# Three steps of a spectral network: the MLP's products in one stretch, and mix 1 ahead of mix 2

## The chip, the cores and the metric

The kernel runs on one core of a Trainium2 chip. The metric is the device time of one execution in microseconds (us), the median of three runs. The engines are called by the profile's names: PE (TensorE), DVE (VectorE), ACT (ScalarE), POOL (GpSimd), SP (SyncE, which issues most DMAs here). L1671 is line 1671 of the kernel's file.

## What is computed

The input is four images of 64 channels and 128 x 128 positions in float32. Four layers follow each other: a box-filter convolution (L0), a spectral block (L1), and two more box-filter convolutions (L2, L3). The change touches L1 alone, which goes four times over every image:

```python
xf = rfft2(layernorm(x))                     # over height and width, per channel
o1 = relu(complex product of xf with w1, + b1)
o2 = complex product of o1 with w2, + b2
o2 = o2 * ((abs(o2.real) > 0.01) | (abs(o2.imag) > 0.01))
x  = x + irfft2(o2)
x  = x + gelu(layernorm(x) @ mw1 + mb1) @ mw2 + mb2      # 64 -> 256 -> 64 channels
```

## The kernel before

L1 is one function, `afno_layers`. Four images times four rounds make 16 runs, numbered n = 0 to 15. The program of each engine is written as a loop over periods n = -2 to 16 and, in each, over 16 steps q = 0 to 15; a step has four slots s = 0 to 3. Semaphores alone order the engines among each other; each engine works through its own program strictly in the order in which the steps and slots issue it.

In period n two things go on side by side. **The MLP of run n** takes one block of 8 image rows per step (block Q = 16n + q). On PE a block needs: `turn` (four transposes, L1734), the first and the second *up* product (`mlp_up`, L1714, two matmuls of 64 rows side by side each), *down* (`mlp_down`, L1725, 128 rows by 64 columns), and `turn_back` (L1740). ACT does `operand` (copies the turned block, L1545), a GELU after each up product (L1539; both up products write the same PSUM tile `wide`, so the next up product waits for the GELU of the one before) and `mlp_delta` (adds the bias to the down product, L1552). DVE adds the turned-back block to the image (`residual`, L1428), and *down* of a block waits for the residual of the block before, since both use the PSUM bank `result`. POOL scales the rows of a block two steps ahead (`normalise`, L1270).

**The spectral half of run n + 1** is dealt to the slots by `parts`. Steps 4 and 5 have the forward transform along the width (16 groups, L1660). From the last slot of step 5 to the second slot of step 10 there is one `spectrum` part a slot, t = 0 to 18, over 17 chunks of the spectrum. In part t PE does mix 2 of chunk t-2 (L1671), mix 1 of chunk t-1 (L1680) and the transform along the height of chunk t (L1689), in this order. ACT evicts mix 1 with a ReLU into the buffer `o1` (L1519) and the transform into `xf` (L1526). `o1` is one buffer, so this ReLU waits for mix 2 of the chunk before. DVE adds the bias to mix 2 (L1397), which uses one PSUM bank, so mix 2 of a chunk waits for the addition of the chunk before; then come the masks of the chunk before that (L1414, L1417), and POOL multiplies (`masked`, L1312). Step 11 has the backward transform (16 groups, four a slot, L1704), which starts when all chunks are masked; DVE and ACT evict its groups in turn (L1422, L1531), four PSUM banks in a ring. Steps 12 and 13 hold four of the eight `inverse` parts (L1642, L1646), and the other four come in steps 0, 1 (slot 3 each) and 4 of the next period; DVE adds each to the image in three instructions (L1366, L1367, L1371; every second part waits first for the image rows that SP has reloaded from DRAM), ACT copies half of it (`odd`, L1495), POOL subtracts it (L1258).

**Statistics.** The layer norms need sums per position: ACT squares a strip of 16 rows (`square`, L1573), DVE sums the strip and its squares (`sum_up`, L1445 and L1447), and a chain of twelve small DVE instructions turns the sums of a set into inverse roots (`root`, L985 to L1005). The chain runs whole in steps 1 and 14, and in two halves in steps 5 and 6 and in step 9 (slots 2 and 3). POOL's `next_y` (L1282), `fold` (L1293, L1295) and `normalise` follow from it. In runs whose image changes next (`fresh`) ACT also copies strips to a stage (`fill_stage`, L1584).

PE's order in a step is: first up product of block Q (`mlp_up(Q, 0)`), part 0, `turn_back(Q - 2)`, `turn(Q + 1)` (in step 11 these two before part 0), part 1, `mlp_up(Q, 1)`, part 2, `mlp_down(Q - 1)`, part 3. The queue of SP issues spills, stage stores and reloads in the order of the steps; a reload waits for the spill of the same rows and for `next_y` (L1179).

Of the kernel before, what the change touches and what calls it, by code (L numbers as in the profile page):

```python
# [32 lines left out]
P = 128  # L33
# [855 lines left out]
FORWARD_SLOT, SPECTRUM_SLOT, BACKWARD_SLOT = 19, 23, 44  # L889
NEXT_SLOTS = (48, 49, 51, 53)  # L890
# [119 lines left out]
def afno_layers(nc, const, w, src, dst, kept, early, s_early, s_early_par, s_last):  # L1010
# [6 lines left out]
    with ExitStack() as ctx:  # L1017
# [134 lines left out]
        with nc.Block() as block:  # L1152
# [183 lines left out]
            def _(dve):  # L1336
# [93 lines left out]
                def sum_up(r, kind, u):  # L1430
                    if kind == 1:
                        n, k = divmod(r + 1, SETS)
                        dve.wait_ge((s_x, s_x_up)[u], INVERSES * n + 2 * k + 2)
                        row = strip_row(k, u)
                        strip = x[:, row:row + SH]
                    else:
                        n, k = divmod(r + 7, SETS)
                        n -= 2
                        if fresh(n):
# [3 lines left out]
                        strip = strip_of(n, k, u)  # L1443
                    i = squares_before(r, kind, u)
                    V.tensor_reduce(stat[:, 0, r % SETS, kind - 1, u * SH:(u + 1) * SH], strip, AX.X, ALU.add)  # L1445
                    dve.wait_ge(s_sq, i + 1)
                    V.tensor_reduce(stat[:, 1, r % SETS, kind - 1, u * SH:(u + 1) * SH], squares_of(r, kind, u), AX.X, ALU.add  # L1447
                                    ).then_inc(s_sq_read, 1)
# [15 lines left out]
                for n, q in periods():  # L1464
                    Q, r = BLOCKS * n + q, SETS * n + q // 4
                    if (n, q) == (-2, 0):
                        scale_weights()
                    if (n, q) == (-2, 10):
                        fold_weights()
                    parts(n, q, 0, inverse, forward, spectrum, backward)  # L1470
                    if 0 <= Q - 2 < BLOCKS * RUNS:
                        residual(Q - 2)
                    if q == 14 and FIRST_ROOT <= r < END_ROOT:
                        root(r, range(ROOT_STEPS))
                    for s in range(1, 4):
                        parts(n, q, s, inverse, forward, spectrum, backward)
                        if s == (3 if q == 5 or q % 4 == 3 and fresh(n) else 1):
                            for strip in (strips_at(n, 12)[1:] if q == 13 else []) + strips_at(n, q)[:1]:
                                sum_up(*strip)
                        if FIRST_ROOT <= r < END_ROOT:  # L1480
                            if q == 1 and s == 1:
                                root(r, range(ROOT_STEPS))
                            if (q, s) in ((5, 3), (9, 2)):
                                root(r, range(ROOT_STEPS // 2))
                            if (q, s) in ((6, 1), (9, 3)):
                                root(r, range(ROOT_STEPS // 2, ROOT_STEPS))

            @block.scalar
            def _(act):
                A = nc.scalar.activation  # L1490
                count = [0]
# [13 lines left out]
                def spectrum(n, t):  # L1505
                    before, l = N_CHUNK * n, layer_of(n)
                    j = t - 1
                    if 0 <= j < N_CHUNK:
                        cols = chunk(j) * P
                        if j == 0:  # L1510
                            act.wait_ge(s_wready, l + 1)
                        act.wait_ge(s_mix1, before + j + 1)
                        if j >= 1:
                            act.wait_ge(s_mix2, before + j)
                        first = 0
                        if j == 1:
                            A(o1[:, 0:1], bank[2][:, 0:1], ACT.Relu, bias=mix1_b0[:, l:l + 1])
                            first = 1
                        A(o1[:, first:cols], bank[2][:, first:cols], ACT.Relu, bias=mix1_b[:, l:l + 1]  # L1519
                          ).then_inc(s_o1, 1)  # L1520
# [66 lines left out]
                for n, q in periods():  # L1587
                    Q = BLOCKS * n + q
                    mlp = 0 <= Q < BLOCKS * RUNS
                    if mlp:  # L1590
                        gelu(Q, 0)
                    parts(n, q, 0, inverse, forward, spectrum, backward)
                    if 0 <= Q + 1 < BLOCKS * RUNS:
                        operand(Q + 1)
# [4 lines left out]
                    if mlp:  # L1599
# [10 lines left out]
                    if 0 <= Q - 1 < BLOCKS * RUNS:  # L1610
# [11 lines left out]
            def _(pe):  # L1622
# [40 lines left out]
                def spectrum(n, t):  # L1663
                    before, l = N_CHUNK * n, layer_of(n)
                    j = t - 2
                    if 0 <= j < N_CHUNK:
                        pe.wait_ge(s_o1, before + j + 1)
                        if j >= 1:
                            pe.wait_ge(s_o2, before + j)
                        for k in range(chunk(j)):  # L1670
                            mm = M(bank[3][:, k * P:(k + 1) * P], o1[:, k * P:(k + 1) * P], mix2[:, l],  # L1671
                                   start=True, stop=True)
                        mm.then_inc(s_mix2, 1)
# [7 lines left out]
                    if t < N_CHUNK:  # L1681
# [9 lines left out]
                        mm.then_inc(s_fh, 1)  # L1691
                    if t == 8:
# [50 lines left out]
                for n, q in periods():  # L1743
                    Q = BLOCKS * n + q
                    mlp = 0 <= Q < BLOCKS * RUNS
                    if mlp:
                        mlp_up(Q, 0)
                    if q != BACKWARD_SLOT // 4:
                        parts(n, q, 0, inverse, forward, spectrum, backward)
# [4 lines left out]
                    if q == BACKWARD_SLOT // 4:  # L1754
                        parts(n, q, 0, inverse, forward, spectrum, backward)
                    parts(n, q, 1, inverse, forward, spectrum, backward)
                    if mlp:
                        mlp_up(Q, 1)
                    parts(n, q, 2, inverse, forward, spectrum, backward)
                    if 0 <= Q - 1 < BLOCKS * RUNS:  # L1760
                        mlp_down(Q - 1)
                    parts(n, q, 3, inverse, forward, spectrum, backward)
# [69 lines left out]
```

## Time and profile before

| | us |
|---|---|
| median of three runs | 3581.84 |
| lowest, highest | 3580.26, 3582.43 |
| the profiled execution | 3576.51 |
| its span in the trace | 3574.7 |

In the 40 slices of the span the granted clock of PE is at full speed through the whole of L1's MLP. A line of a timeline gives the start in us from the span's start, the length in us, engine, line, operation, tiles, the number of records merged into it, and in brackets the engine's idle time before it with what ended it. One float32 matmul leaves two records. PE's records overlap at their ends, so the cost of a block on PE is best read from its start to the start of the next.

### The profile page before, as it was taken

The numbers are of one execution on the slowest core, as the hardware profiler recorded it, in microseconds if no ns is written. First come the engines' busy times: TensorE is split into PE (matmuls) and PEld (weight loads), VectorE is DVE, ScalarE is ACT, GpSimd is POOL, SyncE is SP. The second block draws the span as 40 slices with busy tenths as digits, with TensorE's granted clock in tenths as the row PEclk, the third lists the DMA queues.
The fourth block names the chain that finished last, engine by engine and source line by source line (L and its number), as shares of the span: only waits on it lengthen the run. The fifth ranks groups of instructions, "written<-read, shape, count | busy, mean of one in ns | idle before, by whom it ended". The sixth has DMA issues, their size and how long they took to land. (4 is left out here: it accounts for less than half of the span.)

```text
span 3574.7 us, 52777 instructions
## 1 busy us (share of the span) xinstructions
PE 3260.3 (91%) x18285; PEld 1965.9 (55%) x18285; DVE 2413.1 (68%) x4148; ACT 2210.3 (62%) x3477; POOL 1648.1 (46%) x1389
## 2 busy tenths in 40 slices
PE   6946699999999999998999999999999999979689
PEld 2735364647464646464646464646464646334257
DVE  4956676767676676666666767676767665636677
ACT  3954466666666666667666666666656565646468
POOL 4445545464645454545454545555454543210242
PEclk7968899999999999999999999999999999989889
DMA  9850001010101010313120101111111111356898
GB/s 326 273 183 24 30 31 65 31 65 31 65 30 65 30 65 30 118 48 142 48 89 31 65 30 65 36 65 41 55 42 54 42 54 42 138 193 188 265 301 239
DMA packets 250280, 334.08 MB, mean 93 GB/s; under 512 B 22305, under 2 KB 195617, under 8 KB 242609
## 3 DMA queue, kind: packets, MB, share of 16 engines
q1 hardware_dynamic: 241664, 315.29, 26.0%
q0 software_dynamic: 7904, 15.57, 1.6%
q8 instruction: 144, 2.36, 0.3%
q14 instruction: 104, 0.84, 0.1%
q10 hardware_dynamic: 464, 0.02, 0.0%
HBM read 188.06 MB, written 142.74 MB: 93 GB/s over the span
## 5 line engine op out<-in xcount | busy, mean ns | idle before, releaser
L1539 ACT ACTIVATE images<-a_wide,a_up_b 128x1024 f32<-128x1024 f32 x512 | 569.4, 1112 | 187.9 <-PE a_wide L1714 186.5
L1714 PE MATMUL a_wide<-images 64*128 64x512 f32 x2048 | 579.7, 641 | 37.1 <-ACT images L1539 36.4
L1312 POOL TENSOR_TENSOR images<-a_o,a_mag 128x256 f32<-128x256 f32 (+1 forms) x512 | 360.8, 731 | 401.7 <-DVE a_mag L1417 401.7
L1725 PE MATMUL a_result<-images 128*64 128x512 f32 x2048 | 495.9, 604 | 31.9 <-DVE images L1428 31.7
L1270 POOL TENSOR_TENSOR images<-images,a_stat 128x512 f32<-128x512 f32 x256 | 268.2, 1049 | 520.4 <-DVEq L1462 503.3
L1397 DVE TENSOR_TENSOR a_o<-a_bank,a_mix_b 128x512 f32<-128x512 f32 (+1 forms) x272 | 181.1, 666 | 266.8 <-PE a_bank L1671 260.8
L1689 PEld LDWEIGHTS a_bank<-a_dft_h,a_g 128*128 128x128 f32 x2080 | 272.4, 191 | 129.0 <-issue 129.0
L1671 PEld LDWEIGHTS a_bank<-a_mix,a_o 128*128 128x128 f32 x2080 | 252.8, 191 | 149.7 <-issue 130.9
L1519 ACT ACTIVATE a_o<-a_bank,a_mix_b 128x512 f32<-128x512 f32 (+2 forms) x272 | 181.7, 668 | 202.9 <-PE a_bank L1680 202.9
L1671 PE MATMUL a_bank<-a_mix,a_o 128*128 128x128 f32 x2080 | 298.0, 285 | 5.4 <-DVE a_o L1397 3.2
L1725 PEld LDWEIGHTS a_result<-images 128*64 128x64 f32 x2048 | 128.0, 136 | 313.5 <-issue 290.5
L1447 DVE TENSOR_REDUCE a_stat<-a_sq 128x16 f32<-128x1024 f32 x240 | 290.3, 1210 | 9.4 <-ACT a_sq L1573 8.3
L1258 POOL TENSOR_TENSOR images<-images,a_odd 128x512 f32<-128x512 f32 (+1 forms) x128 | 161.6, 1262 | 288.4 <-DVE images L1367 279.4
L1660 PE MATMUL a_bank<-dft_w,images 128*128 128x128 f32 x2048 | 246.6, 279 | 48.1 <-POOL images L1295 46.1
L1552 ACT ACTIVATE images<-a_result,a_down_b 128x512 f32<-128x512 f32 x256 | 175.8, 687 | 185.4 <-PE a_result L1725 185.1
L1714 PEld LDWEIGHTS a_wide<-images 64*128 64x128 f32 x2048 | 157.3, 185 | 238.9 <-issue 202.6
L1445 DVE TENSOR_REDUCE a_stat<-images 128x16 f32<-128x1024 f32 x232 | 281.3, 1212 | 4.8
L1660 PEld LDWEIGHTS a_bank<-dft_w,images 128*128 128x128 f32 x2048 | 236.0, 193 | 83.7 <-POOL images L1295 46.1
L1428 DVE TENSOR_TENSOR images<-a_result,images 128x512 f32<-128x512 f32 x256 | 175.3, 685 | 156.0 <-PE a_result L1740 155.9
L1689 PE MATMUL a_bank<-a_dft_h,a_g 128*128 128x128 f32 x2080 | 277.3, 275 | 1.8 <-DVE a_g L1390 1.8
L1680 PE MATMUL a_bank<-a_xf,a_mix_fold 128*128 128x512 f32 (+1 forms) x544 | 270.0, 578 | 0.8 <-ACT a_xf L1526 0.8
L1573 ACT ACTIVATE a_sq<-images 128x1024 f32<-128x1024 f32 x216 | 227.5, 1053 | 66.5 <-DVE a_stat L1447 42.8
(203 smaller groups left out, 6064.3 us busy)
## 6 DMA issues: line engine op xcount, KB each, us to landing
rows<-images SPq DMA_DIRECT2D x112, 512.0 KB, 2.8
images<-rows SPq DMA_DIRECT2D x105, 512.0 KB, 4.2
box_xc<-in_x SPq DMA_DIRECT2D x16, 1024.0 KB, 16.3
box_x<-in_x SPq DMA_DIRECT2D x64, 256.0 KB, 4.4
turned<-box_o SPq DMA_DIRECT2D x64, 256.0 KB, 3.5
images<-turned SPq DMA_DIRECT2D x16, 1024.0 KB, 12.3
planes<-box_work SPq DMA_DIRECT2D x64, 256.0 KB, 3.3
box_xc<-planes SPq DMA_DIRECT2D x16, 1024.0 KB, 19.3
```

The costliest lines, as they stand in the source:

```text
L1270: G.tensor_tensor(rows(y2[:, i % 2]), x[:, row:row + HB], r[:, :, None].broadcast_to([P, HB, C]), ALU.mult).then_inc(s_y2, 1)
L1312: ins = G.tensor_tensor(y[n % 2][:, :, to].rearrange("p c k -> p k c"), o2[:, j % 3, lo:4, r], mask[:, lo:4], ALU.mult)
L1445: V.tensor_reduce(stat[:, 0, r % SETS, kind - 1, u * SH:(u + 1) * SH], strip, AX.X, ALU.add)
L1447: V.tensor_reduce(stat[:, 1, r % SETS, kind - 1, u * SH:(u + 1) * SH], squares_of(r, kind, u), AX.X, ALU.add).then_inc(s_sq_read, 1)
L1539: A(hidden[:, i % 2, j], wide[:], ACT.Gelu, bias=up_b2[:, l, j:j + 1]).then_inc(s_hid, 1)
L1573: A(squares_of(r, kind, u), strip, ACT.Square).then_inc(s_sq, 1)
L1660: mm = M(bank[i % 4][:, c * P:(c + 1) * P], y[n % 2][:, 4 * i + c, :], dft_w[:], start=True, stop=True)
L1671: mm = M(bank[3][:, k * P:(k + 1) * P], o1[:, k * P:(k + 1) * P], mix2[:, l], start=True, stop=True)
L1680: M(bank[2][:, 0:cols], mix1_fold[:, l], xf[:, 0:cols], start=True, stop=True).then_inc(s_mix1, 1)
L1689: mm = M(bank[0][:, k * P:(k + 1) * P], g[:, first_kw(t) + k].rearrange("p r c -> p (r c)"), dft_h[:], start=True, stop=True)
L1714: mm = M(wide[:, half * BANK:(half + 1) * BANK], up_fold[cs, l, j * P:(j + 1) * P], yc[cs, i % 2], start=True, stop=True)
L1725: mm = M(result[half * C:(half + 1) * C, :], down[:, l, j, :], hidden[:, i % 2, j, half * BANK:(half + 1) * BANK], start=j == 0, stop=j == ...
```

## The change

`CLOSED = (0, 1, 11)` names three steps. In these PE does `turn_back` and `turn` first, then all parts of the step, then the second up product, the down product and the next block's first up product in one stretch. The other steps keep their order. (The next block's first up product now stands at the end of the step instead of the beginning of the next one, which is the same place in PE's program.) The other engines follow: in the three steps ACT does `operand` before the parts, and the second GELU and `mlp_delta` after all of them; DVE does `residual` first, and sums the strip and its squares in two different slots, the root of step 1 one slot later. Independently of the steps, in the `spectrum` part PE does mix 2 after mix 1 and the transform, in all slots, and ACT's ReLU has two homes, `o1` for even chunks and the inverse's buffer `odd` for odd ones, so that it waits for mix 2 of two chunks before.

```diff
+CLOSED = (0, 1, 11)
...
+        def o1_of(j):
+            return odd[:].rearrange("p h c -> p (h c)") if j % 2 else o1[:]
...
 # DVE
+                    if q in CLOSED and 0 <= Q - 2 < BLOCKS * RUNS:
+                        residual(Q - 2)
                     parts(n, q, 0, inverse, forward, spectrum, backward)
-                    if 0 <= Q - 2 < BLOCKS * RUNS:
+                    if q not in CLOSED and 0 <= Q - 2 < BLOCKS * RUNS:
                         residual(Q - 2)
...
+                    late = (2 if q in CLOSED else 3) if q == 5 or q % 4 == 3 and fresh(n) else 1
                     for s in range(1, 4):
                         parts(n, q, s, inverse, forward, spectrum, backward)
+                        if s == late:
+                            for strip in strips:
+                                sum_up(*strip, 0)
+                                if q not in CLOSED:
+                                    sum_up(*strip, 1)
+                        if s == late + 1 and q in CLOSED:
+                            for strip in strips:
+                                sum_up(*strip, 1)
                         if FIRST_ROOT <= r < END_ROOT:
-                            if q == 1 and s == 1:
+                            if q == 1 and s == (2 if q in CLOSED else 1):
                                 root(r, range(ROOT_STEPS))
...
 # ACT
                 def inverse(n, j):
+                    if j == 0:
+                        act.wait_ge(s_mix2, N_CHUNK * (n + 1) - 1)
...
                         act.wait_ge(s_mix1, before + j + 1)
-                        if j >= 1:
-                            act.wait_ge(s_mix2, before + j)
+                        if before + j >= 2:
+                            act.wait_ge(s_mix2, before + j - 1)
+                        if j == 1 and n:
+                            act.wait_ge(s_x_up, INVERSES * n)
...
                         gelu(Q, 0)
+                    if q in CLOSED and 0 <= Q + 1 < BLOCKS * RUNS:
+                        operand(Q + 1)
                     parts(n, q, 0, inverse, forward, spectrum, backward)
...
                     parts(n, q, 3, inverse, forward, spectrum, backward)
+                    if q in CLOSED and 0 <= Q < BLOCKS * RUNS:
+                        gelu(Q, 1)
...
+                    if q in CLOSED and 0 <= Q - 1 < BLOCKS * RUNS:
+                        mlp_delta(Q - 1)
...
 # PE
                 def spectrum(n, t):
                     before, l = N_CHUNK * n, layer_of(n)
-                    j = t - 2
-                    if 0 <= j < N_CHUNK:
-                        ...
-                        for k in range(chunk(j)):
-                            mm = M(bank[3][:, k * P:(k + 1) * P], o1[:, k * P:(k + 1) * P], mix2[:, l],
-                        mm.then_inc(s_mix2, 1)
                     j = t - 1
...
                         mm.then_inc(s_fh, 1)
+                    j = t - 2
+                    if 0 <= j < N_CHUNK:
+                        pe.wait_ge(s_o1, before + j + 1)
+                        if j >= 1:
+                            pe.wait_ge(s_o2, before + j)
+                        for k in range(chunk(j)):
+                            mm = M(bank[3][:, k * P:(k + 1) * P], o1_of(j)[:, k * P:(k + 1) * P], mix2[:, l],
+                                   start=True, stop=True)
+                        mm.then_inc(s_mix2, 1)
...
+                for n, q in periods():
+                    Q = BLOCKS * n + q
+                    turns_first = q in CLOSED or q == BACKWARD_SLOT // 4
+                    if turns_first:
+                        turns(Q)
+                    parts(n, q, 0, inverse, forward, spectrum, backward)
+                    if not turns_first:
+                        turns(Q)
+                    for s in range(1, 4):
+                        parts(n, q, s, inverse, forward, spectrum, backward)
+                        if s == (3 if q in CLOSED else 1) and 0 <= Q < BLOCKS * RUNS:
+                            mlp_up(Q, 1)
+                        if s == (3 if q in CLOSED else 2) and 0 <= Q - 1 < BLOCKS * RUNS:
+                            mlp_down(Q - 1)
+                    if 0 <= Q + 1 < BLOCKS * RUNS:
+                        mlp_up(Q + 1, 0)
```

(`turns(Q)` is `turn_back(Q - 2)` and `turn(Q + 1)`.)

## Rows read from the trace of the kernel before

**Rows 1.** The page's busy times of the engines.

```profile
PE 3260.3 (91%) x18285; PEld 1965.9 (55%) x18285; DVE 2413.1 (68%) x4148; ACT 2210.3 (62%) x3477; POOL 1648.1 (46%) x1389
```

**Rows 2.** Window of step 9, period 3: length, busy of five engines, clock, DMA.

```profile
1048.65:1064.67 16.02, 16.02 (x98) 10.85 (x96) 12.40 (x24) 9.60 (x13) 6.69 (x10) 1.00 0.09 34
```

**Rows 3.** Timeline of PE, steps 0 to 2 and 9 to 11 of period 3.

```profile
946.25 0.60 PE L1734 MATMUL a_turned<-ident,images 128*128 128x128 f32 x4
947.12 1.13 PE L1714 MATMUL a_wide<-images 64*128 64x512 f32 x4 [0.27 <-ACT images L1539]
948.18 1.94 PE L1725 MATMUL a_result<-images 128*64 128x512 f32 x8
950.05 1.12 PE L1642 MATMUL a_bank<-a_g,a_idft_e 128*128 128x512 f32 x2
...
951.97 1.13 PE L1714 MATMUL a_wide<-images 64*128 64x512 f32 x4
...
963.95 1.94 PE L1725 MATMUL a_result<-images 128*64 128x512 f32 x8 [1.14 <-DVE images L1428]
...
1060.78 1.16 PE L1671 MATMUL a_bank<-a_mix,a_o 128*128 128x128 f32 x8
...
1063.62 1.13 PE L1714 MATMUL a_wide<-images 64*128 64x512 f32 x4
...
1067.47 1.16 PE L1671 MATMUL a_bank<-a_mix,a_o 128*128 128x128 f32 x8
...
1073.04 0.60 PE L1734 MATMUL a_turned<-ident,images 128*128 128x128 f32 x4
1073.48 7.35 PE L1704 MATMUL a_bank<-a_dft_hi,images 128*128 128x128 f32 x64
1080.76 1.13 PE L1714 MATMUL a_wide<-images 64*128 64x512 f32 x4
1081.82 3.84 PE L1704 MATMUL a_bank<-a_dft_hi,images 128*128 128x128 f32 x32
1085.59 1.94 PE L1725 MATMUL a_result<-images 128*64 128x512 f32 x8
```

**Rows 4.** Timeline of DVE, steps 0 to 2 of period 3.

```profile
952.17 0.69 DVE L1366 TENSOR_TENSOR images<-a_bank,images 128x512 f32<-128x512 f32 x1 [2.49 <-PE a_bank L1646]
...
957.19 1.09 DVE L985 SCALAR_TENSOR_TENSOR a_stat<-a_stat 128x64 f32<-128x64 f32 x1
958.31 0.23 DVE L987 SCALAR_TENSOR_TENSOR a_stat<-a_stat 128x64 f32<-128x64 f32 x1
...
963.12 0.68 DVE L1428 TENSOR_TENSOR images<-a_result,images 128x512 f32<-128x512 f32 x1
```

**Rows 5.** Timeline of POOL, step 1 of period 3.

```profile
957.15 1.05 POOL L1270 TENSOR_TENSOR images<-images,a_stat 128x512 f32<-128x512 f32 x1
```

**Rows 6.** SP's issue of reloads around step 0, and the issues' time to landing.

```profile
943.47 4.15 SPq L1183 DMA_DIRECT2D images<-rows  x2
...
images<-rows SPq DMA_DIRECT2D x2, 512.0 KB, 3.5
```

**Rows 7.** Timeline of DVE, steps 9 and 10 of period 3.

```profile
1061.97 0.69 DVE L1397 TENSOR_TENSOR a_o<-a_bank,a_mix_b 128x512 f32<-128x512 f32 x1 [0.81 <-PE a_bank L1671]
...
1063.51 0.22 DVE L997 TENSOR_TENSOR a_stat<-a_stat 128x64 f32<-128x64 f32 x1
1063.76 0.72 DVE L999 SCALAR_TENSOR_TENSOR a_stat<-a_stat 128x64 f32<-128x64 f32 x1
...
1066.16 0.69 DVE L1397 TENSOR_TENSOR a_o<-a_bank,a_mix_b 128x512 f32<-128x512 f32 x1 [0.21 <-DVE a_stat L1005]
```

**Rows 8.** Timeline of PE, step 10 of period -1, the first spectrum.

```profile
365.43 1.13 PE L1671 MATMUL a_bank<-a_mix,a_o 128*128 128x128 f32 x8 [2.06 <-DVE a_o L1397]
```

**Rows 9.** Timeline of POOL, step 10 of period 3.

```profile
1069.24 1.05 POOL L1270 TENSOR_TENSOR images<-images,a_stat 128x512 f32<-128x512 f32 x1
1070.51 2.86 POOL L1312 TENSOR_TENSOR images<-a_o,a_mag 128x256 f32<-128x256 f32 x4 [0.23 <-DVE a_mag L1417]
```

More of the change, by code:

```diff
@@ L1438, in sum_up @@
                         n -= 2
-                        if fresh(n):
+                        strip = strip_of(n, k, u)
+                    to = stat[:, part, r % SETS, kind - 1, u * SH:(u + 1) * SH]
+                    if part == 0:
+                        if kind == 1:
+                            dve.wait_ge((s_x, s_x_up)[u], INVERSES * n + 2 * k + 2)
+                        elif fresh(n):
                             dve.wait_ge(s_stage, 2 * (SETS * fresh_count(n) + k) + u + 1)
@@ L1512, in spectrum @@
                         act.wait_ge(s_mix1, before + j + 1)
-                        if j >= 1:
-                            act.wait_ge(s_mix2, before + j)
+                        if before + j >= 2:
+                            act.wait_ge(s_mix2, before + j - 1)
+                        if j == 1 and n:
+                            act.wait_ge(s_x_up, INVERSES * n)
                         first = 0
                         if j == 1:
-                            A(o1[:, 0:1], bank[2][:, 0:1], ACT.Relu, bias=mix1_b0[:, l:l + 1])
+                            A(o1_of(j)[:, 0:1], bank[2][:, 0:1], ACT.Relu, bias=mix1_b0[:, l:l + 1])
                             first = 1
-                        A(o1[:, first:cols], bank[2][:, first:cols], ACT.Relu, bias=mix1_b[:, l:l + 1]
+                        A(o1_of(j)[:, first:cols], bank[2][:, first:cols], ACT.Relu, bias=mix1_b[:, l:l + 1]
                           ).then_inc(s_o1, 1)
@@ L1588, in _ @@
                     Q = BLOCKS * n + q
-                    mlp = 0 <= Q < BLOCKS * RUNS
-                    if mlp:
+                    if 0 <= Q < BLOCKS * RUNS:
                         gelu(Q, 0)
+                    if q in CLOSED and 0 <= Q + 1 < BLOCKS * RUNS:
+                        operand(Q + 1)
                     parts(n, q, 0, inverse, forward, spectrum, backward)
-                    if 0 <= Q + 1 < BLOCKS * RUNS:
+                    if q not in CLOSED and 0 <= Q + 1 < BLOCKS * RUNS:
                         operand(Q + 1)
@@ L1598, in _ @@
                     parts(n, q, 1, inverse, forward, spectrum, backward)
-                    if mlp:
+                    if q not in CLOSED and 0 <= Q < BLOCKS * RUNS:
                         gelu(Q, 1)
@@ L1609, in _ @@
                     parts(n, q, 2, inverse, forward, spectrum, backward)
-                    if 0 <= Q - 1 < BLOCKS * RUNS:
+                    if q not in CLOSED and 0 <= Q - 1 < BLOCKS * RUNS:
                         mlp_delta(Q - 1)
                     parts(n, q, 3, inverse, forward, spectrum, backward)
+                    if q in CLOSED and 0 <= Q < BLOCKS * RUNS:
+                        gelu(Q, 1)
                     if q == 12:
@@ L1741, in turn_back, with turns @@
                     mm.then_inc(s_back, 1)
[L1743 to L1749, printed above, removed]
+                def turns(Q):
                     if 0 <= Q - 2 < BLOCKS * RUNS:
@@ L1753, in _ @@
                         turn(Q + 1)
[L1754 to L1762, printed above, removed]
+                for n, q in periods():
[14 more added lines that the diff above has]
+                        mlp_up(Q + 1, 0)
         clear(nc, sems)
```

21 lines of the change are left out of this document (6 added, 15 removed).

## The prediction

> **What bounds the kernel now.** I read the page's busy times, then windows of single steps, then the four engines' timelines through the steps that the diff names, in run 3. TensorE (PE) is busy for 91% of the span [rows 1]. Step 9, a spectrum step, is 16.02 us long, PE is busy for all of it, and its granted clock is 1.00, the level of 2.4 GHz [rows 2]. So in the spectrum PE waits for nobody, and an earlier mix 1 or a freer activation buffer has no wait there to remove. PE does wait in the short steps: the second up product starts 0.87 us after the turn where four transposes need 0.44 (1073.48 less the turn at 1073.04), and the gap is ended by ACT's GELU [rows 3]; in step 2 the down product waits 1.14 us for VectorE's (DVE's) residual, which ends at 963.80 and lets it go 0.15 us later [rows 3, 4].
>
> **Steps 0 to 2.** The inverse moves from behind the down product to between the turn and the second up product, so the GELU has time under it: 0.87 - 0.44 = 0.43 us less in step 0, and as much in step 1, whose order is the same. Everything in the sum hangs on who is late next, and in step 2 that is DVE: the residual is queued behind sums, root and the inverse's additions of step 1. What holds this chain is the root's first step, L985: 1.09 us long, ending at 958.28, 0.08 after POOL's normalise ends at 958.20 [rows 4, 5]; the next step takes 0.23, so L985 was held up by some 0.87. POOL gets to that normalise through its own part of the inverse and a fold, which start from DVE's additions; from the first addition at 952.17 to the end of normalise it is 958.20 - 952.17 = 6.03 us. After the change PE's inverse of step 0 ends some 3.5 us sooner (turn 946.25 + 0.44 + 1.92 = 948.61, against 951.97), but the additions also wait for the reload. The second reload of the pair is issued at 943.47 + 4.15 - 0.32 = 947.30 and takes 3.5 to land: 950.8 [rows 6]. So the additions start at about 950.9 and not 952.17, normalise ends at 950.9 + 6.03 = 956.93, L985 just behind it, and the residual and the down product of step 2 come 1.27 us sooner, less than 0.1 for the extra wait on the load: **1.2 us per run**. PE itself is 2 x 0.43 = 0.86 ahead there, against a wait of 1.14, and would be at the down product 0.3 us before DVE lets it go, so DVE sets the gain. The sums of step 1 are no obstacle: they stand behind a residual that stood behind the inverse's additions, and these are now early. Bounds: 0.43 (only step 0's own shift comes through) and 1.3. Of the 16 runs I count 12; runs 0, 7 and 8, whose step 0 carries a stage copy on ACT, I take at nothing (ends 0 and 1.2), and run 15, with no spectrum beside it, at PE's own 0.86. 12 x 1.2 + 0.9 = **-15.3 us**.
>
> **Step 11.** Sixteen backward groups now stand as 8, 4 and 4 between products. Eight take 1080.76 - 1073.48 = 7.28 us with a product at one end; four take 1085.59 - 1081.82 = 3.77 with one at both [rows 3]. With g for a group and e for an edge, 8g + e = 7.28 and 4g + 2e = 3.77: g = 0.90, e = 0.09. In one stretch of sixteen four edges go: 0.35 us, in the 15 runs that have both (0 to 14): **-5.3 us**. The evictions behind it cost nothing as long as DVE and ACT, which take every second group each, stay within the four banks that PE has ahead; the sums, cut in two, stand between them, and one that held an eviction up for longer than three groups would make PE wait for the rest. The Trainium skill, TensorEngine Tiling (Array Packing), Key Properties, says that a change of tiling mode drains TensorE; up (64x128) and down (128x64) are two modes, so the stretch would still pay inside, and counted by changes (five become three) step 11 would give 0.18 a run, and the sum be +7.6 us. The rows charge the edge beside full-array work, and an up product costs 1.06 before a down product (947.12 to 948.18) as before a backward group (1080.76 to 1081.82), so I keep 0.35.
>
> **The spectrum's end, steps 9 to 11.** This is the term with the other sign. Mix 2 now comes after mix 1 and the transform of its slot. PE's total stays, but mix 2 of chunk 14, which started at 1060.78 as the first block of its slot, becomes the last, just ahead of the up product at 1063.62: a block that ends its slot ends within 0.1 us of the next product's start, so at about 1063.70 and not at 1060.78 + 1.16 = 1061.94: its results reach DVE 1.76 us later [rows 3]. In most slots DVE has idle time for that. Not here: behind this addition (L1397 at 1061.97) stand its masks and the second half of a root, and the next addition, chunk 15, starts at 1066.16, 0.21 us behind the root's end at 1065.95 [rows 7]. So chunk 15 moves by the whole 1.76, to 1067.92, and ends at 1068.61; mix 2 of chunk 16 waits for it (one PSUM bank) and starts 0.15 later at 1068.76, not 1067.47: **PE stands still for 1.29 us**, with up, down and next up of step 10 behind it. The trace has this very wait once, in the first spectrum: 2.06 us on L1397 before the last mix 2 [rows 8]. Then the tail: the first backward group starts at 1073.48, 0.11 after POOL's last masked product (1070.51 + 2.86 = 1073.37), so there is no slack either [rows 3, 9]. POOL's normalise moves by 1.76 with the masks before it, and had 0.22 us of idle behind it (1069.24 + 1.05 to 1070.51): the four masked products start at least 1.54 later, at most 1.77. I take 1.6 for the whole delay, ends 1.29 (POOL hides its part) and 1.77. The first spectrum, though it has no MLP beside it, I price like the others (ends 0 and 1.77), so it meets 16 spectra: 16 x 1.6 = **+25.6 us**. Nothing gives it back: steps 12 to 15 start from PE's inverses and shift as a whole.
>
> **Edits at nothing.** SP's queue and POOL's program are not touched. The two activation buffers' new waits (for the inverse's last reader and for mix 2 of two chunks ago) lie a slot or more behind work long done. Moving the deltas and GELUs later on ACT in the three steps puts them where step 2 has them today, and there no transpose waits for them; if ACT were late, the turn-back of the next step would be.
>
> **Sum.** 25.6 - 15.3 - 5.3 = +5.0 us. The profiled execution is 3576.51 us by its own clock (span 3574.7), 5.3 under the median of the three runs shown, and would become 3581.5; carried to the median 3581.84, **3586.8 us**, 0.14% more. A measurement of this kernel can tell about 0.2%, 7.2 us, from no change, so this is a forecast of no measurable change made of two large terms.
>
> **Rivals.** *Faster: the root gets out of POOL's way.* The second half of the root takes 1065.95 - 1063.51 = 2.44 us for six steps; the first takes 0.22, but the second, which runs beside POOL's masked products, 0.72 [rows 7], and the third is like it. If the later order lets them run alone, about 0.9 comes off the chain, and the tail costs 0.4 a run: 6.4 - 20.6 = -14.2, 3567.6 us. Against it: POOL's masked products follow the same masks as the root does, so both shift together. With the tail wholly hidden it would be -20.6, 3561.2.
>
> *Slower: steps 0 to 2 don't pay.* Place: L985 in step 1. The additions now run as soon as the reload lands, and POOL's normalise and the root come to the same moment, 956.9. If the load lands a little later, or POOL's fold runs longer, the root is held as long as today and only the 0.43 of step 0 comes through: 25.6 - 5.3 - 12 x 0.43 - 0.9 = +14.2, 3596.0 us. It decides at the point where normalise ends after 958. The Trainium skill, SBUF — State Buffer, Terms, makes the hold-up a rule: VectorE and GpSimd share a port pair under a lock held for a full instruction, and the loser waits it out. L985 above agrees.
>
> *The change does not do what it says*: mix 1 ahead buys nothing, as said; that is in the forecast.
>
> **How the numbers follow.** Forecast 0.46, faster rival 0.26, slower rival 0.28. The forecast's own bounds (loss 20.6 to 28.3, gains 11.3 to 25.3) give 3577 to 3599 and reach past +7.2 in a fifth of its cases. So faster 0.26, within 0.2% 0.38, slower 0.36. The range takes in both rivals with their bounds, but not the wholly hidden tail: 3564 to 3599.
>
> **What would show it.** Right: a wait of PE before the last mix 2 of a spectrum (L1671) on L1397, over 1 us in every run; the first backward group behind POOL's masked product; no wait on ACT between turn and second up in steps 0 and 1; L985 in step 1 still held by normalise but ending some 1.2 us nearer to the step's start; step 11 shorter by 0.35. Wrong: no PE idle in step 10 (then the tail was hidden and the kernel is faster), or step 2's wait for the residual grown by as much as steps 0 and 1 shrank.

## The result, and the profile after

The changed kernel takes 3587.96 us (median of 22 runs, 3584.02 to 3590.65) against 3580.28 (22 runs, 3578.04 to 3582.43): a ratio of 1.0022, 95% interval 1.0015 to 1.0028, or 7.7 us more. The forecast was 3586.8, within a range of 3564 to 3599, so it held; what follows asks whether it held for its reasons, since it was the difference of two terms several times as large.

PE is busy as long as before (3260.3 us in [rows 1]), in a profiled span of 3585.3 us. The page's busy times after:

```profile
PE 3259.9 (91%) x18285; PEld 1966.9 (55%) x18285; DVE 2406.2 (67%) x4148; ACT 2198.2 (61%) x3477; POOL 1648.8 (46%) x1389
```

So PE does the same work and stands still longer. To see where, I cut each period at the first PE product of every step and compared the steps. Run 3, steps 0, 1, 2, 10 and 11, first the kernel before, then the changed one (columns: window, its length, busy time of PE, PE's weight loads, DVE, ACT and POOL with instructions, PE's granted clock, DMA share, GB/s):

```profile
945.76:953.02 7.26, 6.99 (x30) 2.65 (x28) 3.88 (x5) 4.85 (x6) 2.47 (x2) 1.00 0.33 106
953.02:960.30 7.28, 7.00 (x30) 2.65 (x29) 6.87 (x14) 4.95 (x6) 4.59 (x3) 1.00 0.19 75
960.30:966.88 6.58, 5.16 (x27) 2.06 (x25) 5.51 (x9) 4.37 (x5) 4.26 (x3) 1.00 0.00 0
...
1064.67:1072.55 7.88, 7.88 (x45) 4.19 (x43) 6.02 (x13) 4.20 (x5) 4.88 (x7) 1.00 0.00 0
1072.55:1092.28 19.73, 19.73 (x154) 16.46 (x152) 8.38 (x11) 9.02 (x13) 12.10 (x7) 1.00 0.23 81
```

```profile
947.56:954.29 6.73, 6.73 (x31) 2.60 (x29) 4.63 (x6) 4.97 (x6) 2.66 (x3) 1.00 0.36 115
954.29:961.02 6.73, 6.73 (x31) 2.60 (x29) 5.99 (x14) 4.95 (x6) 4.42 (x3) 1.00 0.20 79
961.02:967.39 6.37, 5.15 (x27) 2.06 (x25) 5.30 (x9) 4.36 (x5) 4.25 (x3) 1.00 0.01 3
...
1065.29:1074.41 9.12, 7.93 (x45) 4.22 (x43) 7.94 (x17) 4.13 (x5) 5.38 (x8) 1.00 0.00 0
1074.41:1094.25 19.84, 19.57 (x154) 16.31 (x152) 8.41 (x11) 9.14 (x13) 12.62 (x7) 1.00 0.25 80
```

Steps 0 to 2 fall from 21.12 to 19.83 us. Step 10 grows by 1.24 with PE idle for 1.19 of its 9.12, and step 11 grows by 0.11 although PE is busy for 0.16 less there. PE's timeline through these places says what it waits for, answering to [rows 3] (start, length, engine, line, instruction, tiles, and in brackets the idle time before it and what ended it):

```profile
948.49 1.02 PE L1667 MATMUL a_bank<-a_g,a_idft_e 128*128 128x512 f32 x2
...
950.30 1.13 PE L1739 MATMUL a_wide<-images 64*128 64x512 f32 x4
951.36 1.94 PE L1750 MATMUL a_result<-images 128*64 128x512 f32 x8
953.23 1.13 PE L1739 MATMUL a_wide<-images 64*128 64x512 f32 x4
...
964.46 1.94 PE L1750 MATMUL a_result<-images 128*64 128x512 f32 x8 [0.94 <-DVE images L1433]
...
1069.36 1.13 PE L1714 MATMUL a_bank<-a_mix,a_o 128*128 128x128 f32 x8 [1.19 <-DVE a_o L1402]
...
1075.78 14.56 PE L1729 MATMUL a_bank<-a_dft_hi,images 128*128 128x128 f32 x128 [0.28 <-POOL images L1317]
```

The closed steps have no wait inside; step 2's down product still waits for the residual, 0.94 us after 1.14. Mix 2 of chunk 16 (L1714) waits 1.19 us for the addition of chunk 15, where nothing waited before, and the sixteen backward groups, now in one stretch, wait for POOL's masked product. DVE and POOL there, the lines of [rows 7] and [rows 9]:

```profile
1064.34 0.69 DVE L1402 TENSOR_TENSOR a_o<-a_bank,a_mix_b 128x512 f32<-128x512 f32 x1 [0.82 <-PE a_bank L1714]
...
1066.12 0.72 DVE L1000 SCALAR_TENSOR_TENSOR a_stat<-a_stat 128x64 f32<-128x64 f32 x1
1066.88 0.66 DVE L1002 SCALAR_TENSOR_TENSOR a_stat<-a_stat 128x64 f32<-128x64 f32 x1
...
1068.53 0.69 DVE L1402 TENSOR_TENSOR a_o<-a_bank,a_mix_b 128x512 f32<-128x512 f32 x1 [0.21 <-DVE a_stat L1006]
...
1071.97 0.82 DVE L1422 TENSOR_SCALAR a_mag<-a_mag 128x256 f32<-128x256 f32 x1
```

```profile
1066.04 1.42 POOL L1317 TENSOR_TENSOR images<-a_o,a_mag 128x256 f32<-128x256 f32 x2 [3.29 <-DVE a_mag L1422]
...
1071.61 1.04 POOL L1275 TENSOR_TENSOR images<-images,a_stat 128x512 f32<-128x512 f32 x1
1072.87 2.85 POOL L1317 TENSOR_TENSOR images<-a_o,a_mag 128x256 f32<-128x256 f32 x4 [0.23 <-DVE a_mag L1422]
```

From step 9's start (1048.65 before, 1049.26 after) the addition of chunk 15 begins 19.27 us in and not 17.51: 1.76 later. POOL's last four products begin 1.75 later.

Two places were not foreseen. In runs 7 and 8, step 2 grows instead of shrinking. Its window in run 7, before and after, and PE's rows there after:

```profile
1671.21:1676.70 5.49, 5.15 (x26) 2.06 (x25) 4.63 (x6) 4.36 (x5) 4.25 (x3) 1.00 0.22 91
```

```profile
1672.26:1681.32 9.06, 6.80 (x27) 2.34 (x25) 6.20 (x13) 4.36 (x5) 5.90 (x4) 0.81 0.37 149
```

```profile
1676.75 2.81 PE L1750 MATMUL a_result<-images 128*64 128x512 f32 x8 [1.98 <-DVE images L1433]
1679.49 1.90 PE L1739 MATMUL a_wide<-images 64*128 64x512 f32 x4
```

PE waits 1.98 us for the residual, and the two products behind the wait take 2.81 and 1.90 us where they take 1.94 and 1.13 elsewhere: the granted clock of the step is 0.81, so part of it ran at the level of 1.2 GHz. In run 8 step 2 does the same, but step 4 gives 1.28 us of it back: before, PE waits 1.06 us there for POOL's normalise, and now that it comes late it doesn't. And in the first spectrum, PE waits 2.07 and 2.91 us (answering to [rows 8]; before, the two waits were 1.18 and 2.06):

```profile
362.34 1.13 PE L1714 MATMUL a_bank<-a_mix,a_odd 128*128 128x128 f32 x8 [2.07 <-DVE a_o L1402]
366.38 1.84 PE L1714 MATMUL a_bank<-a_mix,a_o 128*128 128x128 f32 x7 [2.91 <-DVE a_o L1402]
```

The view ends inside the second product, which takes 2.05 us in all, in place of 1.13 before: from its start at 366.38 to 373.0 the granted clock is 0.50, and the backward transform behind it takes 0.58 us longer than before. By these two lengths (an estimate) some 1.5 of the 2.6 us that the first spectrum loses in this trace are the lower clock's.

The whole account, each number a sum of step differences (after less before, us) between the two traces:

```
steps 0 to 2, 12 ordinary runs   -15.2   (-1.11 to -1.40 each)
steps 0 to 2, run 0 / run 15      -2.5 / -1.1
steps 0 to 2, runs 7 and 8        +2.9
step 10                          +18.6   (+1.25 in nearly each of 15 runs)
step 11                           +1.8   (+0.12 in each of 15 runs)
the first spectrum                +2.6
steps 4, 6 and 7                  +1.2
all steps                         +8.5
```

The last line but one is step 6 (+0.08 a run), step 7 of runs 6 and 7 (+0.48 each) and step 4 (-1.0 in all, run 8's -1.28 above all); the first two are in the trace of the new order alone too, and I did not follow them to a cause. The two spans differ by 10.6 us. Most of the rest, 2.2, lies behind the last step of run 15; in the traces of the experiments that stretch is 0.9 to 4.4 us longer than in the trace of before, also where the old order is kept, so it is not the change's.

### The profile page after: what moved, and what is told of

Its sections match the earlier page's. It is cut to its first block and busy times, and to the rows that moved or that the text cites. A ratio compares the mean times of both kernels' runs of the same rounds, so it can differ in the third digit from the quotient of the medians.

```text
span 3585.3 us, 52776 instructions
## 1 busy us (share of the span) xinstructions
PE 3259.9 (91%) x18285; PEld 1966.9 (55%) x18285; DVE 2406.2 (67%) x4148; ACT 2198.2 (61%) x3477; POOL 1648.8 (46%) x1389
## 5 line engine op out<-in xcount | busy, mean ns | idle before, releaser
L1455 DVE TENSOR_REDUCE a_stat<-a_sq 128x16 f32<-128x1024 f32 x240 | 290.7, 1211 | 10.4 <-ACT a_sq L1593 8.6
L1696 PE MATMUL a_bank<-a_xf,a_mix_fold 128*128 128x512 f32 (+1 forms) x544 | 290.3, 615 | 3.8 <-ACT a_xf L1546 3.8
L1729 PE MATMUL a_bank<-a_dft_hi,images 128*128 128x128 f32 x2048 | 234.9, 277 | 8.9 <-POOL images L1317 8.9
L1729 PEld LDWEIGHTS a_bank<-a_dft_hi,images 128*128 128x128 f32 x2048 | 231.8, 193 | 12.8 <-POOL images L1317 12.8
L1565 ACT ACTIVATE images<-a_turned 128x512 f32<-128x512 f32 x256 | 152.8, 597 | 103.7 <-PE a_turned L1759 103.7
```

Source lines behind the costliest of these rows:

```text
L1455: V.tensor_reduce(to, squares_of(r, kind, u), AX.X, ALU.add).then_inc(s_sq_read, 1)
L1696: M(bank[2][:, 0:cols], mix1_fold[:, l], xf[:, 0:cols], start=True, stop=True).then_inc(s_mix1, 1)
L1729: mm = M(bank[i % 4][:, c * P:(c + 1) * P], y[n % 2][:, 4 * i + c, :], dft_hi[:], start=True, stop=True)
```

## The experiments

Times are medians of 5 runs (11 for the old order in the last slots); the kernel before ran beside them at 3581.4, 3581.01 and 3580.99 us. Ratios are to it, with 95% intervals.

**The closed steps alone, and the new order alone.** The first takes the spectrum's order, its waits and its one buffer back to what they were; the second leaves no step closed.

```diff
                 def spectrum(n, t):
                     before, l = N_CHUNK * n, layer_of(n)
+                    j = t - 2
+                    if 0 <= j < N_CHUNK:
+                        pe.wait_ge(s_o1, before + j + 1)
...
-                        if before + j >= 2:
-                            act.wait_ge(s_mix2, before + j - 1)
+                        if j >= 1:
+                            act.wait_ge(s_mix2, before + j)
```

> The closed steps 0, 1 and 11 stay; the spectrum keeps mix 2 ahead of mix 1 and one home for the activation. Theory (the two parts are independent: the closed steps gain, the spectrum's new order loses at its end): steps 0 to 2 keep their -1.27 us in the 12 ordinary runs, with about -2.5 in run 0, -1.1 in run 15 and +1.5 in each of runs 7 and 8, step 11 shows its -0.41 without the wait that stood behind it, so -15.8 - 6.6 = -22 us: about 3558 us against 3580. Rival (the closed steps hold VectorE and ScalarE up, and the loss at the spectrum's end is partly theirs): steps 10 and 11 stay +0.5 us or more a run even in the old order, and the time is 3568 us or more.

```diff
-CLOSED = (0, 1, 11)
+CLOSED = ()
```

> No step is closed; mix 1 ahead of mix 2 and two homes for the activation stay. Theory (independent parts): steps 6, 10 and 11 lose 0.08 + 1.25 + 0.53 us in each of 16 runs, so +30 us: about 3610 us against 3580, with TensorE's wait of about 1.2 us for the addition of chunk 15 ahead of mix 2 of chunk 16. Rival (the closed steps share the loss): at most +15 us, 3595 us or less.

Measured: **3556.7 us** for the closed steps alone, ratio 0.9933 (0.992 to 0.9947); **3611.96** for the new order alone, 1.0085 (1.0071 to 1.0098). That is -24.7 and +30.6 us, and their sum, +5.9, is near the +7.7 of both together, so the parts are independent. Run 3's steps 10 and 11 of the closed steps alone:

```profile
1058.07:1065.95 7.88, 7.88 (x45) 4.19 (x43) 6.02 (x13) 4.21 (x5) 4.88 (x7) 1.00 0.00 0
1065.95:1085.30 19.35, 19.35 (x155) 16.31 (x153) 8.42 (x11) 9.14 (x13) 12.14 (x7) 1.00 0.25 82
```

Step 10 is the 7.88 of before, and step 11 is 0.38 shorter with PE busy throughout; steps 0 to 2 keep -1.27 us (mean of the 12 runs). In the new order alone, run 3's step 10 is 9.12 us with the same wait:

```profile
1079.30 1.13 PE L1714 MATMUL a_bank<-a_mix,a_o 128*128 128x128 f32 x8 [1.19 <-DVE a_o L1402]
```

Its steps 10 and 11 lose 1.25 and 0.51 us a run, 26.2 us in all, its first spectrum 4.8, and steps 0 to 2 of the 12 ordinary runs sum to +0.1. No spectrum step, 5 to 9, is shorter anywhere in runs 0 to 15: mix 1 ahead buys nothing. The rival that the closed steps share the loss falls.

**What the last mix 2 waits for.** Two edits that leave the rest of the changed kernel alone. In the last three slots mix 2 goes first again:

```diff
                     before, l = N_CHUNK * n, layer_of(n)
+                    j = t - 2
+                    if 0 <= j < N_CHUNK and t >= 16:
...
                     j = t - 2
-                    if 0 <= j < N_CHUNK:
+                    if 0 <= j < N_CHUNK and t < 16:
```

> The changed kernel, but in the spectrum's last three slots mix 2 stands ahead of mix 1 again. Theory (the addition of chunk 15 is late because VectorE does the second half of the root between it and the addition of chunk 14, and the addition of chunk 14 waits for a mix 2 that now comes after mix 1 and a transform): VectorE gets chunk 14 about 0.85 us earlier, the root ends that much earlier, TensorE's wait ahead of mix 2 of chunk 16 falls from 1.2 to about 0.3 us, -0.85 to -1.3 us in 16 runs: 3567 to 3575 us. Rival (GpSimd's masked products after the spectrum are the bound, whatever TensorE does): TensorE's wait moves to the first backward product, and the time stays within 4 us of 3588. Rival (a change of order in the middle costs what it gains): 3584 us or more.

Or DVE does the whole root of step 9 before the addition of chunk 14:

```diff
-                            if (q, s) in ((5, 3), (9, 2)):
+                            if (q, s) == (9, 2):
+                                root(r, range(ROOT_STEPS))
+                            if (q, s) == (5, 3):
                                 root(r, range(ROOT_STEPS // 2))
-                            if (q, s) in ((6, 1), (9, 3)):
+                            if (q, s) == (6, 1):
```

> The changed kernel, but VectorE does all twelve instructions of step 9's root in the third quarter of the step, none after the addition of chunk 14. Theory (the root's second half between two additions is what the last mix 2 waits for): the addition of chunk 15 follows its product at once, TensorE's wait of 1.2 us ahead of mix 2 of chunk 16 goes, mix 2 of chunk 15 waits some 0.2 us for the addition of chunk 14 instead, and the masked products start up to 0.9 us earlier: -0.8 to -1.2 us in 16 runs, 3569 to 3575 us. Rival (VectorE has no slack at all in step 9, so wherever the root stands its time falls on the chain): within 4 us of 3588.

Measured: 3574.05 us (0.998, 0.9971 to 0.999) and **3568.05 us** (0.996, 0.9946 to 0.9973). Both are inside or a little below what the theory expected, far from 3588. In the first PE's wait is 0.27 us and step 10 loses 0.34; in the second the wait is gone and step 10 loses 0.07. DVE and PE with the root whole:

```profile
1059.57 0.72 DVE L988 SCALAR_TENSOR_TENSOR a_stat<-a_stat 128x64 f32<-128x64 f32 x1
...
1061.97 0.23 DVE L1000 SCALAR_TENSOR_TENSOR a_stat<-a_stat 128x64 f32<-128x64 f32 x1
1062.23 0.23 DVE L1002 SCALAR_TENSOR_TENSOR a_stat<-a_stat 128x64 f32<-128x64 f32 x1
...
1063.45 0.69 DVE L1402 TENSOR_TENSOR a_o<-a_bank,a_mix_b 128x512 f32<-128x512 f32 x1 [0.21 <-DVE a_stat L1006]
...
1065.50 0.69 DVE L1402 TENSOR_TENSOR a_o<-a_bank,a_mix_b 128x512 f32<-128x512 f32 x1 [0.43 <-PE a_bank L1716]
```

```profile
1066.34 1.13 PE L1716 MATMUL a_bank<-a_mix,a_o 128*128 128x128 f32 x8
```

The addition of chunk 15 (1065.50) now waits for its product and not for the root, and mix 2 of chunk 16 has no wait left. The root also got shorter: L1000 and L1002 take 0.23 us each, not 0.72 and 0.66, because POOL has no work beside them any more:

```profile
1059.48 1.42 POOL L1317 TENSOR_TENSOR images<-a_o,a_mag 128x256 f32<-128x256 f32 x2 [2.47 <-DVE a_mag L1422]
1065.15 1.43 POOL L1317 TENSOR_TENSOR images<-a_o,a_mag 128x256 f32<-128x256 f32 x2 [4.25 <-DVE a_mag L1422]
```

POOL is idle from 1060.90 to 1065.15; L988, which starts beside the first of these rows, still takes 0.72. Of the 20 us that this edit brings against the changed kernel, step 10 accounts for 17.7 in the traces (18.6 less 1.0). Step 11 keeps its +0.11.

**Is the root's move a gain of its own?** The control: the same move with the spectrum's old order.

> Closed steps with the spectrum's old order, and the whole root of step 9 in the third quarter. It is the control for the same move under the new order, which took 20 us off. Theory (the root's second half is dear only where mix 1 and the transform go ahead of the mix 2 whose sum it delays): in the old order TensorE does not wait there, so 3554 to 3560 us, within 3 us of the closed steps alone. Rival (the move is a gain of its own, since the root's instructions run faster with GpSimd idle beside them): 3540 to 3550 us. A loss of 3 to 8 us is possible too, if the additions in the third and fourth quarter now wait for the longer root.

Measured: 3557.46 us (0.9936, 0.9922 to 0.9949), the same as the closed steps alone within the runs' spread (3556.01 to 3560.21 against 3555.32 to 3558.07). L1000 and L1002 take 0.23 us here as well, and it is worth nothing. So DVE's time there is dear only under the new order, as the theory said.

**Is what stays in step 11 POOL's lateness?** On top of the whole root, DVE makes the masks of chunk 14 ahead of the addition of chunk 15:

```diff
+                    if t == 17:
+                        masks(n, 14)
                     j = t - 2
...
-                        if 0 <= j < N_CHUNK:
+                        if 0 <= j < N_CHUNK and t != 17:
                             masks(n, j)
```

> The changed kernel with the root whole in step 9's third quarter, and in the slot of the spectrum's last mix 1 VectorE makes the masks of chunk 14 ahead of the addition of chunk 15. Theory (what is left at the spectrum's end, +0.5 us in step 11, is GpSimd: the masks of chunk 14 come late, so GpSimd's product and its normalise come late, and the normalise holds VectorE's next mask, 0.82 instead of 0.44 us): the masks start about 1.4 us earlier, GpSimd's normalise about 0.5 us earlier, step 11 falls to its -0.4 us: 16 x 0.5 = 8 us less than 3568, so 3558 to 3563 us. Rival (VectorE only changes the order of its debts: the addition of chunk 15 now comes 1 us later and mix 2 of chunk 16 waits for it): +0.3 to +0.8 us in step 10, 3566 to 3575 us.

Measured: 3568.86 us (0.9965, 0.9951 to 0.9979), no gain over 3568.05: the theory's time was missed. Its mechanism was half right. Steps 10 and 11 of run 3, and the last mix 2:

```profile
1061.16:1069.53 8.37, 7.94 (x44) 4.20 (x42) 6.23 (x12) 4.13 (x5) 6.02 (x9) 1.00 0.00 0
1069.53:1088.83 19.30, 19.30 (x154) 16.28 (x152) 8.41 (x11) 9.14 (x13) 11.98 (x6) 1.00 0.25 82
```

```profile
1064.49 1.13 PE L1718 MATMUL a_bank<-a_mix,a_o 128*128 128x128 f32 x8 [0.43 <-DVE a_o L1404]
```

Step 11 is down to 19.30, so it was POOL, started late by the masks, that it waited for. But step 10 is up to 8.37, since the addition of chunk 15 now comes behind two sets of masks: the rival's +0.3 to +0.8. Under the new order either the addition or the masks are late; DVE has no room for both.

**Runs 7 and 8.** The closed steps alone, with steps 0 and 1 of these two runs left open:

```diff
+def closed(n, q):
+    return q in CLOSED and not (q < 2 and n in (7, 8))
```

> Closed steps with the spectrum's old order, as in the run of the closed steps alone, but steps 0 and 1 of runs 7 and 8 (the two after runs whose strips ScalarE copies to the stage) are left open. Theory (there VectorE waits for ScalarE's stage copy and squares, so a TensorE that is ahead in step 1 only waits longer in step 2, and its clock may fall to the lower level behind that wait): step 0 to 2 of runs 7 and 8 are again as before the change (each within 0.1 us, instead of -0.27, -1.8 and +1.9 to +3.5), the granted clock of their step 2 is full, all other runs keep -1.6 us: 3553 to 3556.5 us, 0.3 to 3 us less than the closed steps alone, which the times may not tell apart but the steps do. Rival (what is lost in runs 7 and 8 comes from the steps ahead, or the lower clock is a chance event that falls anywhere): step 2 of run 7 or 8 still shows +1.5 us or more.

Measured: 3556.19 us (0.993, 0.9917 to 0.9944); as expected, the times do not tell it from 3556.7. The steps do: steps 0 to 2 of both runs are back within 0.02 us of before, the granted clock of step 2 is 1.00. With these steps closed, step 2 of run 7 and of run 8 in the closed steps alone:

```profile
1657.47:1666.50 9.03, 6.77 (x26) 2.34 (x25) 6.20 (x13) 4.36 (x5) 5.87 (x4) 0.81 0.36 147
1839.43:1846.83 7.40, 5.14 (x26) 2.05 (x24) 6.19 (x13) 4.36 (x5) 4.25 (x3) 1.00 0.00 0
```

In run 8 the same wait (1.97 us) did not bring the clock down, and the step is 1.63 us shorter. Over the eight traces with these steps closed that is 9 of 16: the wait is certain, the lower clock behind it is not.

**More steps closed.** Steps 4 and 12 too, in the old order.

```diff
-CLOSED = (0, 1, 11)
+CLOSED = (0, 1, 4, 11, 12)
```

> Closed steps with the spectrum's old order, with steps 4 and 12 closed too. Theory (closing pays by the edges between the MLP's products and the full-height ones, wherever TensorE does not wait for another engine): about -0.4 us in step 4 and -0.15 to -0.4 in step 12, in 15 to 16 runs: 3545 to 3550 us against 3556.7. Rival (the later second half of the hidden layer and the later delta come back as waits, since ScalarE and VectorE have copies and sums of their own there): step 5 or 13 loses what step 4 or 12 gains, and the time is 3555 us or more.

Measured: 3608.68 us (1.0075, 1.0062 to 1.0089). The theory fell and the rival was too mild: step 4 itself loses 2.7 us in most runs and step 12 loses 0.96. PE in step 4 of run 3:

```profile
983.22 2.02 PE L1677 MATMUL a_bank<-dft_w,images 128*128 128x128 f32 x16 [0.86 <-DVE images L1372]
986.62 2.05 PE L1677 MATMUL a_bank<-dft_w,images 128*128 128x128 f32 x16 [1.38 <-DVE images L1372]
```

There the up and down products stood between the inverse and the forward transform, and covered DVE's additions that the forward waits for. Closing takes that cover away, and the loss is in the step itself, not in the one behind it as the rival had it. In run 3 the two waits of these rows are 2.24 of the 2.74 us that the step loses; another 0.33 is a wait for ACT. PE's timeline of steps 0, 1 and 11 after the change shows no wait on DVE.

**The first spectrum.** On top of the whole root, the first spectrum alone in the old order.

```diff
                     before, l = N_CHUNK * n, layer_of(n)
+                    j = t - 2
+                    if 0 <= j < N_CHUNK and not n:
...
                     j = t - 2
-                    if 0 <= j < N_CHUNK:
+                    if 0 <= j < N_CHUNK and n:
```

> The changed kernel with the root whole in step 9's third quarter, and the first spectrum alone in the old order (mix 2 ahead of mix 1). Theory (the first spectrum, which has no MLP beside it, pays 2.6 to 4.8 us for the new order, since TensorE waits there for the chain of one chunk and has nothing to put under it, and it is a large part of what stays above the old order): the steps of the first spectrum come back to within 1 us of before the change, the others stay as in the run with the root whole: 3563 to 3566 us against 3568. Rival (the first spectrum's time is a matter of the lower clock and the start, not of the order): its steps still lose 2.5 us or more, 3567 to 3570 us.

Measured: 3568.22 us (0.9965, 0.9952 to 0.9979), not told apart from 3568.05, and so outside the time that the theory expected. In the traces the first spectrum loses 0.8 us against 4.3 with the new order there. Over all traces it loses 0.0 to 1.2 us in the five that have the old order there and 2.6 to 4.8 in the five that have the new one (one of them not in the last three slots), so the order costs it something in the traces, in part through the lower clock behind a longer wait; in the medians that stays open.

**The best version** is the closed steps alone, 24.7 us faster than before and 31 faster than the changed kernel; with runs 7 and 8 left open it is the same by its times.

## Why the prediction was right, point by point

- *Steps 0 to 2, -1.2 a run.* Right, by its own chain. From step 0's start (945.76 before, 947.56 after) DVE's first addition comes at 5.11 us and not 6.41 ([rows 4]: 952.17), and it waits for the reload, as worked out. The residual follows by 1.29 (963.63, from 963.12 in [rows 4]). The twelve runs sum to -15.2 where 12 x 1.2 was -14.4. PE's own lead was sized too low, at 0.43 a step: steps 0 and 1 give 0.54 each, since the inverse behind the transposes is 0.11 shorter too (948.49 to 950.30, against 950.05 to 951.97 in [rows 3]), and run 15 gives 1.1 and not 0.86. In the twelve runs this changes nothing, because DVE sets the time of step 2. Two sums of the working are off, without effect on the forecast: PE's inverse ends 3.36 us sooner and not some 3.5, and by the prediction's own numbers PE would wait 1.14 + 0.86 - 1.27 = 0.73 us for the residual and not 0.3; with the lead that it really has, 1.09, and DVE's 1.29 that is the 0.94 of the trace. The root's first step is still held until normalise ends, but for less:

```profile
952.67 0.69 DVE L1371 TENSOR_TENSOR images<-a_bank,images 128x512 f32<-128x512 f32 x1 [1.18 <-DMA images<-rows]
...
958.25 0.55 DVE L986 SCALAR_TENSOR_TENSOR a_stat<-a_stat 128x64 f32<-128x64 f32 x1
...
963.63 0.68 DVE L1433 TENSOR_TENSOR images<-a_result,images 128x512 f32<-128x512 f32 x1
```

- *Runs 0, 7 and 8 at nothing.* The weakest step, and the error has two signs. Run 0 gains 2.5, over its upper end of 1.2; not all of it need be the closed steps', for the granted clock of its step 0 is 0.76 before, and 0.88 after with 0.79 in step 1 (so the MLP's first step is not at full speed, against what was read from the 40 slices). Steps 0 to 2 of runs 7 and 8 lose 1.5 each in this trace, outside their ends (0 to a gain): ACT's stage copy and the square behind it (1665.12 to 1669.56 in run 7's trace) set DVE's sum, root and residual, so PE's lead of step 1 is waited off in step 2, and the lower clock behind that wait makes it a loss. That a wait can cost more than its length was not in the working. The two errors all but cancel, which is luck.
- *Step 11, 0.35 for four edges.* Right: 0.39, as the closed steps alone show; that it is the edges which go is argued from the rows, and no run changes them one by one. The Trainium skill, TensorEngine Tiling (Array Packing), Key Properties, has a drain at each change of tiling mode; counting by changes alone would have given 0.18, and the measurement keeps to the edges beside full-height work.
- *The spectrum's end, +1.6 x 16.* The mechanism is right: chunk 15 moves by 1.76, as computed, and PE's wait is 1.19 (step 10 +1.25, forecast 1.29). The size was a little low: POOL's tail is 0.51 and not 0.31, so 1.75 a run in 15 runs, 26.2 us, close to the upper end of 1.77. The term that was mis-sized is POOL's 0.22 us of idle time, taken as slack. DVE's last addition moves by 1.38 only, but the mask behind it (L1422) runs beside normalise and takes 0.82 us, where it took 0.44 before and takes 0.29 alone; so it ends just behind normalise, and the masked products move by nearly the whole 1.76. The mask before the change:

```profile
1069.99 0.44 DVE L1417 TENSOR_SCALAR a_mag<-a_mag 128x256 f32<-128x256 f32 x1
```

- *The first spectrum like the others.* 2.6 in this trace, 4.8 in another: over its bound of 1.77. What the working lacked is the clock: it is at the lower level behind the longer wait.
- *The faster rival* (the root gets out of POOL's way) did not come about by itself: masks, masked products and root shifted together, as the point against it said. Moved by hand, the root does get shorter, though the control shows that this alone is worth nothing in the old order. The Trainium skill, SBUF — State Buffer, SBUF: two separate sides, says that a DVE instruction with two SBUF inputs or in a two-port mode and a POOL instruction shut each other out; L1000 with 0.72 us beside POOL and 0.23 without agrees.
- *The slower rival* (steps 0 to 2 don't pay) fell: the load was in time and normalise ended 1.3 us earlier in the step.
- *Mix 1 ahead buys nothing*: shown by the new order alone.

Together, -15.8 (steps 0 to 2) - 5.8 (step 11's edges) + 26.2 + 2.6 (spectra) + 1.2 (small steps) = +8.4 in the traces, where the forecast had -15.3 - 5.3 + 25.6 = +5.0.

The time agrees better than the sum does, and some of that is luck. By the medians the closed steps alone bring 24.7 us where 20.6 were forecast, and the new order alone costs 30.6 where 25.6 were forecast: both terms are about a fifth larger, and the errors cancel. The spectra cost 28.8 us in this trace, a little over the 28.3 that the bounds allowed. The 3586.8 also stands on the median of three runs before, 3581.84, where 22 runs gave 3580.28; the change itself is 7.7 us and not 5.0, and its interval, 0.15 to 0.28%, makes it a small measurable loss, not the unmeasurable one of the forecast.

## What to carry to other kernels

A change that moves the time little may be two large changes: try the halves alone before judging it. Putting an independent product earlier pays only where its engine waits, and it delays what it overtakes; follow that to the engine with the fullest queue, here VectorE with a root between two additions. Before gathering products into one stretch, ask what they cover where they stand now.

## What was not expected of the hardware

- A wait of PE of 1.96 to 1.98 us went with a granted clock of the step of 0.81 to 0.83 in 9 of 16 cases and of 1.00 in the others; where it fell, as in run 7 after the change, the two products behind it took 4.71 us in place of 3.07 (2.81 + 1.90 against 1.94 + 1.13). It is not particular to the closed steps: PE's wait of 1.82 us in step 4 of run 6, which all eleven traces have, went with a granted clock of 0.88 in three of them (one is the new order alone) and of 1.00 in the others.
- POOL held DVE's short root instructions for 0.4 to 0.5 us each, but not its reductions: in step 9 of run 3 a sum of squares (L1455) starts inside a pair of masked products, the kind that held the root, and keeps its usual 1.21 us:

```profile
1057.43 1.43 POOL L1317 TENSOR_TENSOR images<-a_o,a_mag 128x256 f32<-128x256 f32 x2 [1.09 <-DVE a_mag L1422]
...
1058.39 1.21 DVE L1455 TENSOR_REDUCE a_stat<-a_sq 128x16 f32<-128x1024 f32 x1
```
